# Second-layer products of six experts as three fp32r products, with feature-major weighting, in a one-core decoder layer

**Profiler page.** One profiled execution on the slowest core, in us unless ns is written; L12 is line 12 of the kernel. 1 busy time (PEld: TensorE's weight loads), 2 busy tenths in 40 slices (PEclk: granted clock), 3 DMA queues, 4 the chain that ended last, 5 costly groups with the idle time before them and its releaser, 6 DMA issues.

```text
span 158.4 us, 3251 instructions
## 1 busy us (share of the span) xinstructions
PE 152.7 (96%) x1127; PEld 125.0 (79%) x1127; DVE 90.3 (57%) x272; ACT 87.2 (55%) x246; POOL 62.0 (39%) x110
## 2 busy tenths in 40 slices
PE   6999999999999999988999999999999999999994
PEld 6856676666778777456687978979999999999993
DVE  1467667667774377779885554548944535141113
ACT  3016776655676268668735729469733543435530
POOL 1526977878875255356936400106510100000000
PEclk9999999999999999999999999999999999999999
DMA  4999422199000000000000000000000001000001
GB/s 121 236 269 352 89 70 66 20 287 299 1 0 0 4 0 0 0 0 4 2 0 4 0 2 0 4 0 0 0 4 0 0 4 33 0 0 6 0 0 33
DMA packets 15503, 7.57 MB, mean 48 GB/s; under 512 B 7256, under 2 KB 14464, under 8 KB 15488
## 3 DMA queue, kind: packets, MB, share of 16 engines
q1 hardware_dynamic: 15216, 7.24, 17.8%
q10 hardware_dynamic: 272, 0.13, 0.3%
HBM read 7.11 MB, written 0.26 MB: 47 GB/s over the span
## 4 chain that ended last, share of the span: by engine, by line
PE 92%; ACT 2%; DVE 2%; issue 1%; POOL 1%; ACTq 0%; POOLq 0%
PE bank L715 18%; PE bank L547 10%; PE bank L562 10%; PE bank L576 10%; PE bank L535 8%; PE bank L695 5%; PE bank L697 5%; PE bank L696 5%; PE bank L592 5%; PE bank L517 4%; PE bank L487 3%; PE bank L651 2%; PE bank L618 2%; PE bank L641 1%; PE bank L642 1%
## 5 line engine op out<-in xcount | busy, mean ns | idle before, releaser
L383 ACT ACTIVATE probs<-bank,nmax 128x256 f32<-128x256 f32 x64 | 29.8, 476 | 21.7 <-DVE nmax L865 21.7
L295 POOL TENSOR_SCALAR probs<-probs,rden 128x256 f32<-128x256 f32 x64 | 29.8, 478 | 27.4 <-DVE rden L870 27.3
L433 ACT ACTIVATE hid<-bank,b1s 128x256 f32<-128x256 f32 x64 | 25.1, 476 | 18.8 <-PE bank L697 18.7
L715 PE MATMUL bank<-w,hid 128*128 128x128 f32 x256 | 31.2, 276 | 0.0
L715 PEld LDWEIGHTS bank<-w,hid 128*128 128x128 f32 x256 | 29.9, 192 | 0.6 <-issue 0.5
L865 DVE TENSOR_REDUCE nmax<-bank 128x2 f32<-128x512 f32 x32 | 20.6, 684 | 9.2 <-PE bank L547 9.1
L391 ACT ACTIVATE probsT<-bank 128x512 f32<-128x512 f32 x32 | 19.1, 596 | 10.4 <-PE bank L562 10.4
L562 PEld LDWEIGHTS bank<-ident,probs 128*128 128x128 f32 x128 | 14.5, 141 | 9.2 <-issue 7.5
L562 PE MATMUL bank<-ident,probs 128*128 128x128 f32 x128 | 20.1, 279 | 1.6 <-ACT probsT L391 1.0
L1017 DVE SCALAR_TENSOR_TENSOR xr<-bank,wgt,xr 128x128 f32<-128x128 f32 x32 | 9.8, 346 | 17.7 <-PE bank L715 17.6
L695 PE MATMUL bank<-xThi,w1hi 128*128 128x256 f32 x64 | 19.7, 307 | 0.0
(11 more groups left out here) (99 smaller groups left out, 215.9 us busy)
## 6 DMA issues: line engine op xcount, KB each, us to landing
w1raw<-L_ffn_W SPq DMA_DIRECT2D x8, 256.0 KB, 3.6
w<-L_ffn_W SPq DMA_DIRECT2D x8, 256.0 KB, 4.8
wqkv<-L_attn_w_qkv SPq DMA_DIRECT2D x4, 256.0 KB, 4.5
wqkv<-L_attn_w_qkv SPq DMA_DIRECT2D x4, 128.0 KB, 3.5
ctx_sb<-ctx SPq DMA_DIRECT2D x1, 512.0 KB, 5.0
wo<-L_attn_w_o SPq DMA_DIRECT2D x1, 512.0 KB, 6.0
out<-xr SPq DMA_DIRECT2D x4, 64.0 KB, 1.5
xr<-x ACTq DMA_DIRECT2D x1, 128.0 KB, 2.9
```

The lines of the kernel that those rows point to most:

```text
L295: last = nc.gpsimd.tensor_scalar(probs[:, u % NP, t], probs[:, u % NP, t], rden[:, u, t:t + 1], 1.0, ALU.mult, ALU.mult)
L383: last = nc.scalar.activation(probs[:, u % NP, t], bank_scores[u % NS][:, t * S:(t + 1) * S], ACT.Exp, bias=nmax[:, u, t:t + 1], accum_out ...
L433: last = nc.scalar.activation(hid[:, p % NHID, i], bank_hidden[p % 4][:, i * S:(i + 1) * S], ACT.Gelu, bias=b1s[:, c:c + 1])
L715: last = nc.tensor.matmul(expert_bank(n, g)[:, g * P:(g + 1) * P], hid[:, (2 * n + c // 2) % NHID, c % 2, g * P:(g + 1) * P], w2[:, e, c], ...
```

**Starting point.**

| what | before |
|---|---|
| device time, median of 3 runs | 159.96 us (159.94 to 160.33) |
| the profiled execution, its own time | 160.26 us |
| its span in the profile | 158.4 us |
| TensorE busy | 152.7 us (96%) |
| VectorE, ScalarE, GpSimd busy | 90.3, 87.2, 62.0 us |
| chain that ended last | PE 92%, ACT 2%, DVE 2%, issue 1%, POOL 1% |
| gelu, 128x256, mean | 476 ns, two for one half of an expert |
| VectorE, copy of 128x512 | 692 ns |
| VectorE, subtraction of 128x256 | 424 ns |

**Reference program.**

```python
def reference(x, ctx_1024, ...):            # x (2, 256, 128), ctx (2, 512, 128), fp32
    x = x + attn(layernorm(x), w_qkv, w_o)          # 16 heads of 64, softmax
    x = x + xattn(layernorm(x), ctx_1024, alpha, beta)
    x = x + ffn(layernorm(x), W1, b1, W2, b2, Wr, br)
    return x

def ffn(x, W1, b1, W2, b2, Wr, br):         # 8 experts, D 128, hidden 512
    xf = x.reshape(-1, D)
    logits = xf @ Wr + br
    thresh = top_k(logits, 2)[0][:, 1:2]
    weights = softmax(where(logits >= thresh, logits, -inf), axis=-1)
    h = gelu(einsum('td,edh->eth', xf, W1) + b1[:, None, :], approximate=False)
    expert_out = einsum('eth,ehd->etd', h, W2) + b2[:, None, :]
    out = einsum('etd,te->td', expert_out, weights)
    return out.reshape(B, S, D)
```

**Modification.** For n = 8 to 13 (`SPLIT`) W2 is split into a high and a low part by GpSimd (experts 0 to 2 in slots 8 to 10 of the attention, 3 to 5 among the experts), the hidden values are rounded by GpSimd (`round_hidden`) and their rest is formed by VectorE (`rest_hidden`) a slot ahead, and the second layer is 12 fp32r products of 256 tokens with the features in the partitions, in three banks in turn. The token weights of these experts go to DRAM and come back spread over all partitions; VectorE multiplies the products by them, GpSimd adds the terms up, TensorE turns the total back and VectorE adds it to the residual. Experts 14 and 15 stay as before. The hidden tiles are 4 buffers in place of 8. On ScalarE some copies and similarity functions change places; the router of batch 1 is moved one to two slots ahead; `scale_and_offset` moves from VectorE to GpSimd. Left out below are the new semaphores, the function that moved, and its call.

```diff
@@ -32,7 +32,9 @@
     BIASED = 1
 
 
-    NQK, NP, NPT, NHID, NW, NS = 3, 4, 4, 8, 4, 3
+    NQK, NP, NPT, NHID, NW, NS = 3, 4, 4, 4, 4, 3
+
+    SPLIT = range(E, NE - 2)
     SCALE = float(N) ** -0.5
     assert D == P and N == 64 and S == 256 and B == 2 and K == 512 and HID == 512 and HC == 4
 
@@ -50,11 +52,14 @@
         xr = sb("xr", [P, TT, D])
         ctx_sb = sb("ctx_sb", [P, B * KT, D])
         ctxT = sb("ctxT", [P, B, K])
-        wqkv = sb("wqkv", [P, 3, H * N])
         wo = sb("wo", [P, PAIRS, D])
         ab = sb("ab", [P, 2])
         nab = sb("nab", [P, 4])
-        w1raw = sb("w1raw", [P, NW, HID])
+
+        with nc.sbuf_tensor("w1raw", [P, NW, HID], F32) as w1raw:
+            pass
+        w2lo_first = sb("w2lo_first", [P, NW, HC, D], F32R)
+        w2hi = sb("w2hi", [P, len(SPLIT), HC, D], F32R)
         w1hi = sb("w1hi", [P, E, HID], F32R)
         w1lo = sb("w1lo", [P, E, HID], F32R)
@@ -75,11 +80,9 @@
         xTlo = sb("xTlo", [P, T], F32R)
 
         v = sb("v", [P, TT, H * N])
-        qk = sb("qk", [P, NQK, 2 * S])
         nmax = sb("nmax", [P, UNITS, QT])
         den = sb("den", [P, UNITS, QT])
         rden = sb("rden", [P, UNITS, QT])
-        probs = sb("probs", [P, NP, QT, S])
         probsT = sb("probsT", [P, NPT, QT, S])
         oT = sb("oT", [P, STEPS, S])
 
@@ -114,12 +117,29 @@
         wgtT = sb("wgtT", [E, T])
         hid = sb("hid", [P, NHID, 2, S])
 
+
+        with nc.sbuf_tensor("wqkv", [P, 3, H * N], F32) as wqkv, nc.sbuf_tensor("qk", [P, NQK, 2 * S], F32) as qk,                 nc.sbuf_tensor("probs", [P, NP, QT, S], F32) as probs:
+            pass
+        w2lo = sb("w2lo", [P, 3, HC, D], F32R)
+        hid_hi = sb("hid_hi", [P, 4, 2, S], F32R)
+        hid_lo = sb("hid_lo", [P, 4, 2, S], F32R)
+
+
+        def w2_rest(m):
+            return w2lo_first[:, m] if m < 3 else w2lo[:, m - 3]
+
+        rows = nc.dram_tensor("rows", [E, S], F32, kind="Internal").ap()
+        wide = probsT[:, :, :, :].rearrange("p n t s -> p (n t) s")
+        term = sb("term", [P, 2, S])
+        total = sb("total", [P, S])
+
         bank = [stack.enter_context(nc.psum_tensor(f"bank{n}", [P, 512], F32)) for n in range(8)]
         bank_scores, bank_turned = bank[0:3], bank[3:5]
         bank_proj, bank_o, bank_m = bank[5:8]
 
         bank_hidden = [bank[2], bank[0], bank[1], bank[3]]
         bank_expert = [bank_proj, bank_o]
+        bank_split = [bank_proj, bank_o, bank_m]
 
 
         ONE_TURNED = 20
...
@@ -224,6 +254,8 @@
 
 
         VPIECES = [(0, 0), (1, 0), (0, 1), (1, 1), (2, 0), (3, 0), (2, 1), (3, 1)]
+
+        SUMS = [QT * (E - 1), QT * (NE - len(SPLIT) - 1)]
 
         NORMS = [(0, 0), (0, 1), (1, 0), (2, 0), (1, 1), (2, 1)]
 
@@ -259,8 +291,14 @@
                 first_layer(e)
             for e in range(E):
                 sp.dma_start(w2[:, e], W2[e].rearrange("(c p) d -> p c d", p=P)).then_inc(ld_w2[e], 16)
+            sp.wait_ge(wgtT_ready, B)
+            sp.dma_start(rows[:, :], wgtT[:, S:T]).then_inc(gathered, 16)
+            sp.wait_ge(gathered, 16)
+            for m, count in ((0, 1), (1, 2), (3, 3)):
+                e = SPLIT[m] - E
+                sp.dma_start(wide[:, e:e + count], rows[e:e + count].partition_broadcast(P)).then_inc(wide_ready[m], 16)
             for t in range(TT):
-                sp.wait_ge(summed, QT * (E * (t // QT + 1) - 1) + t % QT + 1)
+                sp.wait_ge(summed, SUMS[t // QT] + t % QT + 1)
                 sp.dma_start(out_t[:, t], xr[:, t]).then_inc(stored, 16)
             sp.wait_ge(stored, 16 * TT)
 
@@ -316,6 +354,40 @@
                     pool.wait_ge(iota_ready, 1)
                 nc.gpsimd.tensor_scalar(mask[:, t % QT], iota_k[:, :], idxf[:, t:t + 1], None, ALU.is_equal)\
                     .then_inc(mask_ready, 1)
+
+            def split_second(m):
+                e = SPLIT[m] - E
+                pool.wait_ge(ld_w2[e], 16)
+                if m == 3:
+                    pool.wait_ge(proj_psum, STEPS)
+                    pool.wait_ge(v_psum, len(VPIECES))
+                nc.gpsimd.tensor_copy(w2hi[:, m], w2[:, e]).then_inc(w2hi_ready, 1)
+                pool.wait_ge(w2hi_ready, m + 1)
+                nc.gpsimd.tensor_tensor(w2_rest(m), w2[:, e], w2hi[:, m].bitcast(F32), ALU.subtract).then_inc(w2lo_ready, 1)
+
+            def round_hidden(n, half):
+                k = 2 * SPLIT.index(n) + half
+                pool.wait_ge(h_ready, 2 * n + half + 1)
+                if k == 0:
+
+                    pool.wait_ge(out_done, 1)
+                if k >= 4:
+                    pool.wait_ge(eo_psum, n - 1)
+                nc.gpsimd.tensor_copy(hid_hi[:, k % 4], hid[:, (2 * n + half) % NHID]).then_inc(hid_hi_ready, 1)
+
+            def add_term(n):
+                m = SPLIT.index(n)
+                pool.wait_ge(term_ready, m + 1)
+                if m > 1:
+                    pool.wait_ge(term_added, m - 1)
+                else:
+                    pool.wait_ge(term_ready, 1)
+                nc.gpsimd.tensor_tensor(total[:, :], total[:, :], term[:, m % 2], ALU.add).then_inc(term_added, 1)
+
+            def scale_and_offset():
+                pool.wait_ge(ld_ab, 32)
+                nc.gpsimd.tensor_scalar(nab[:, 0:2], ab[:, :], -1.0, None, ALU.mult)
+                nc.gpsimd.tensor_scalar(nab[:, 2:4], ab[:, :], 0.5, None, ALU.mult).then_inc(const_ready, 1)
 
             nc.gpsimd.memset(ident[:, :], 0.0).then_inc(zeroed, 1)
             nc.gpsimd.memset(half[:, :], -0.5).then_inc(const_ready, 1)
@@ -333,6 +405,13 @@
             scale_queries(2)
 
             for i in range(STEPS):
+                if i == 8:
+                    scale_and_offset()
+                    split_second(0)
+                if i == 9:
+                    split_second(1)
+                if i == 10:
+                    split_second(2)
                 if i == 10:
                     root(2)
                 if i == 12:
@@ -344,10 +423,11 @@
                     split_hi(i)
                 if i == 11:
                     offset_exponential(0)
-                    offset_exponential(1)
                 if i == 12:
                     sigmoid(0)
                 normalise(2 * i + 1)
+                if i == 11:
+                    offset_exponential(1)
                 if i < E:
                     split_lo(i)
                 if i == 12:
@@ -360,7 +440,17 @@
             one_hot(3)
             sigmoid(2)
             sigmoid(3)
+            for m in range(3, len(SPLIT)):
+                split_second(m)
             root(5)
+            for n in SPLIT[0:3]:
+                round_hidden(n, 0)
+                round_hidden(n, 1)
+            for n in SPLIT[1:]:
+                if n + 2 in SPLIT:
+                    round_hidden(n + 2, 0)
+                    round_hidden(n + 2, 1)
+                add_term(n)
 
         @block.scalar
         def _(act):
@@ -449,17 +539,18 @@
                     copy_v(1)
                 if i == 11:
                     sim_exponential(0)
-                    sim_exponential(1)
+                if i >= 1:
+                    copy_turned(2 * i - 2)
                 if i == 12:
                     simT_tanh(1)
-                if i >= 1:
-                    copy_turned(2 * i - 2)
                 if i == 16:
                     router_tanh(0)
                 if i < STEPS:
                     exponentials(2 * i + 1)
                 if i >= 1:
                     copy_turned(2 * i - 1)
+                if i == 11:
+                    sim_exponential(1)
                 if i == 15:
                     copy_x3nT(0)
 
@@ -469,10 +560,10 @@
                 if n == 3:
                     sim_exponential(2)
                     sim_exponential(3)
+                if n == 8:
+                    router_tanh(1)
                 gelu(2 * n)
                 gelu(2 * n + 1)
-                if n == 8:
-                    router_tanh(1)
                 if n == 3:
                     simT_tanh(2)
                     simT_tanh(3)
@@ -697,6 +788,32 @@
                     last = nc.tensor.matmul(dst, w1lo[:, e, cols], xThi[:, tok], start=False, stop=True)
                 last.then_inc(h_psum, 1)
 
+            def expert_out_split(n):
+
+                m = SPLIT.index(n)
+                pe.wait_ge(w2lo_ready, m + 1)
+                if m < 2:
+                    pe.wait_ge(summed, QT * (n - 1))
+                elif m == 2:
+                    pe.wait_ge(x2_ready, B)
+                else:
+                    pe.wait_ge(term_ready, m - 2)
+                for c in range(HC):
+                    pe.wait_ge(hid_lo_ready, 2 * m + c // 2 + 1)
+                    k = (2 * m + c // 2) % 4
+                    dst = bank_split[m % 3][:, 0:S]
+                    nc.tensor.matmul(dst, w2hi[:, m, c], hid_hi[:, k, c % 2], start=(c == 0), stop=False)
+                    nc.tensor.matmul(dst, w2hi[:, m, c], hid_lo[:, k, c % 2], start=False, stop=False)
```

(96 more changed lines are left out.)

**Outcome.** Faster: a run takes 0.74% less time than it did.

The changed kernel takes 158.96 us (158.66 to 158.98, 4 runs) beside 159.99 us for the kernel before on the same chip: a ratio of 0.9926, 95% interval 0.9909 to 0.9943, so 1.2 us (0.9 to 1.5) faster. The span of the profiled execution went from 158.4 to 157.1 us.

What follows compares the result with a forecast made beforehand. The prediction took TensorE, which never rests in the last third, as the bound there: 160.0 - 2.2 (second layers, net) - 0.3 (attention) + 0.1 (logits a slot earlier) gives about 157.5 us, range 156.4 to 159.4.

Steps and rivals of the forecast that it cites:

- The new preparation should hide: Per expert, GpSimd's and VectorE's preparation takes about 1.8 us each against a 2.74 us period, so TensorE should not wait.
- A pass of 256 columns at 0.114 us: New second layers: twelve such passes take 1.37 us per expert, 0.41 less than before; six experts give 2.5 us.
- The total's turning, 0.22 us: Turning the experts' total costs what turning a normalised pair of tiles costs, 0.22 us, leaving a net gain of 2.2 us.
- ScalarE's order: Attention: TensorE's 1.0 us wait for a turned copy shrinks by perhaps 0.8 us when moved ahead of the second similarity exponential.
- The splits of w2, 0.5 us lost at the root: Attention: only the third split, ahead of the root at 58.98 us, hurts; the turning at 61.51 slips by about 0.5 us.
- The router a slot ahead, 0.1 us lost: Computing the router's logits a slot earlier costs 0.1 us.
- The way to the other side, 161.0 us: Splits cost the attention 1.5 us without copy gain; rounding and rest miss six experts by 0.3 us each; slower: chance 0.08.

**Why the forecast had the direction, and missed half of the gain.**

The forecast was 157.5 us, 2.4 less than before; the changed kernel took 158.96 beside 159.99 us, by the ratio 1.2 us less (0.9 to 1.5). The direction came from where it was expected, the second layers and ScalarE's order; a wait that the forecast put at nothing took 1.0 of the 1.2 us that are missing.

**The main cause: the gain of the cheaper second layers is there, and a loop between GpSimd and VectorE takes 1.0 us of it back.** TensorE does six second layers in 12 passes each of 0.118 us, 1.42 instead of 1.78 us, 2.2 us in all, less 0.22 us for turning the total. But ahead of experts 12 and 13 it stands for 0.33 and 0.54 us, with slow first passes 1.0 us together. It waits there for the rest of the hidden values, which waits for the rounding on GpSimd, which waits behind the addition of a term, which waits for VectorE's weighting, which stands behind the rests of the expert before. One turn of that loop took 3.41 us, and a slot of TensorE takes 2.8. With the addition moved one slot later, and nothing else, the kernel took 157.97 us on a chip where the kernel before took 160.24, about 1.2 us less than the changed kernel by the ratios (0.8 to 1.5; in the traces the last weighting starts 0.9 us earlier), and both gaps were gone. With one more addition in the loop it took 160.00 us on that chip, 0.9 us more than the changed kernel by the ratios, and TensorE's recorded wait for the rests rose from 0.5 to 1.7 us, though GpSimd stood idle for 1.1 to 1.6 us ahead of each addition in the loop.

The steps of the forecast, one by one:

- *"The new preparation should hide": wrong, and the step that failed.* It compared each engine's busy time per expert, about 1.8 us on GpSimd and on VectorE, with a period of 2.74 us, and the chain gelu, rounding, rest of one expert, 2.6 us, with its room of 3.4. Both sizes came out somewhat larger (about 2.2 us on GpSimd and 2.0 on VectorE; 2.8 us for the chain of expert 11), and both still fit. It didn't ask what GpSimd's rounding stands behind in its own order. The sum around the loop is 1.17 (two roundings) + 1.14 (from their end to the end of the rests) + 0.33 (until the end of the weighting) + 0.09 (hand-over) + 0.68 (the addition, until the next rounding) = 3.41 us, and that is what counts. The early experts don't show it, as GpSimd rounds the first four before it adds anything: the loop first binds at expert 12.
- *A pass of 256 columns at 0.114 us: mis-sized.* In the new second layers a pass took 0.118 us, so one took 1.42 and not 1.37 us: 0.3 us over six. The first layer behind expert 9 took 0.118 us a pass too, those behind experts 8, 10 and 11 took 0.114. Passes of the first layer took 0.118 us around 107 to 111 us in the kernel before too, and 0.114 to 0.116 near its end. What sets that is open.
- *The total's turning, 0.22 us: right.* It took 0.22 us.
- *ScalarE's order (a turned copy ahead of the second similarity exponential), 0.8 us gained: right.* TensorE's wait of 1.0 us for the turned copy and one of 0.5 us behind it are gone, and two of 0.3 us came in their place. With the old order put back the kernel took 159.78 us beside 160.24 for the kernel before, 0.8 us more than the changed kernel by the ratios (0.4 to 1.1), and TensorE reached the experts 0.75 us later.
- *The splits of w2, 0.5 us lost at the root: right in size, as far as it was measured.* The root moved from 58.98 to 60.48 us, the turning of the normalised pair held TensorE for 0.58 instead of 0.22 us, and the scores behind it started 0.5 us later; with ScalarE's old order the experts were reached 0.40 us later than before the change, and that holds all that was changed in the attention besides, not the splits alone. But the cause is wider than a root that comes late. With the split behind the root, the root was back at 58.89 us and the kernel took 158.84 us, no clear difference; VectorE's two normalisings beside the split then took 1.70 instead of 0.60 us. The Trainium skill bears on this ("SBUF — State Buffer", section "SBUF: two separate sides"): a VectorE instruction that works in a two-port mode, or has two SBUF inputs while GpSimd's instruction reads SBUF, shares a pair of ports with GpSimd as an exclusive lock, and whichever starts first holds it for the whole instruction while the other stands. The traces agree that one of the two is held and not both slowed: the second normalising ended 0.08 us after GpSimd's subtraction, and a rounding of 0.62 us took up to 1.30 us where a rest of 0.67 us was being formed. By the recorded starts that rounding had begun 0.15 us ahead of the rest, though, and it was the one that was held.
- *The router a slot ahead, 0.1 us lost: met in size, by another cause.* Between the turning of the last norm's tiles and the end of expert 7's slot the changed kernel lost 0.11 us, but only 0.04 of it in the products of the router's logits (0.38 instead of 0.34 us); the rest is first-layer passes that took up to 0.118 instead of 0.114 us. That the sum fits is luck.
- *The way to the other side, 161.0 us: didn't happen.* It had the attention lose 1.5 us where 0.40 was lost without ScalarE's new order, and the chain of rounding and rest miss each of the six experts by 0.3 us. TensorE waited for two experts alone, and through the loop.

So 2.4 forecast, less 1.0 for the loop, less 0.3 for the passes, is 1.1 us, and 1.2 was measured.

How much of the loop's 3.41 us comes from VectorE and GpSimd stretching each other isn't settled. The first rest of a turn starts when the first rounding ends and took 1.07 us beside the second rounding, where one alone takes 0.69. That points to some 0.4 us a turn, which is argued and wasn't tried.

**What to carry to other kernels.**

When work is moved to helper engines a slot ahead, don't stop at their busy share. Write down each engine's order and go round every closed path over engines (round, rest, weight, add, round): if one turn is longer than the period of the bound engine, the bound engine will wait, however idle the helpers are. Here the trace showed it as the same idle time of 1.56 us on GpSimd ahead of two additions in a row, and the remedy was cheap: move the operation whose result nobody needs soon, here the addition of a term, one turn later.

**What the runs showed of the hardware that was not expected.**

GpSimd and VectorE stretch each other's work on SBUF: two normalisings of 128x128 took 1.70 us beside a split on GpSimd and 0.60 us alone (one of them 1.44 us, to 0.08 us behind the end of GpSimd's subtraction), and a rounding of 128x512 on GpSimd 0.62 us alone and 1.30 us at worst beside VectorE's subtraction, in the timeline of the changed kernel:

```profile
133.11 1.30 POOL L376 CAST hid_hi<-hid 128x512 fp32r<-128x512 f32 x1
```

Moving an operation of GpSimd out of one chain can therefore lengthen a neighbour on VectorE, as it did with the split put behind the root. And an fp32r pass of 256 columns comes every 0.118 us in some stretches and every 0.114 in others, at a granted clock of 1.00 in all of them; what sets that is open.
